# Splitting the last experts' first weights in the router, and a new order on VectorE in layer 1 attention

### What does this kernel compute?

```python
# layer 1 attention, x = layernorm(h)
qkv = (x @ W_qkv).reshape(b, n, 3, H, DH)
...
kv = jnp.einsum('bhnm,bhnd->bhmd', k_p, v)       # k_p, q_p = phi(k), phi(q)
out = jnp.einsum('bhnm,bhmd->bhnd', q_p, kv)
...
out = out / (normalizer + 1e-06)
...
x_attn = x_attn @ W_proj + b_proj
y = x + x_attn
...
return (y - mu) * jax.lax.rsqrt(var + LN_EPS) * gamma + beta
# the last layer
expert_in = jnp.einsum('bsec,bsd->becd', dispatch, normed)
h = jax.nn.relu(jnp.einsum('becd,edf->becf', expert_in, wi))
expert_out = jnp.einsum('becf,efd->becd', h, wo)
```

### What was edited?

In `stage_l1_attention` VectorE computes the first statistics and the first norm of batch b+2 at the start of step b instead of at the end of step b-1, with the copy of `aT` between the two:

```diff
                 for b in range(B):
                     if b >= 1:
+                        if b + 2 < B:
+                            first_statistics(b + 2)
                         copy_aT(b - 1)
+                        if b + 2 < B:
+                            first_norm(b + 2)
                         add_attended(b - 1)
...
                     attended(b)
-                    if b + 3 < B:
-                        first_statistics(b + 3)
-                        first_norm(b + 3)
```

```diff
+                for g in range(2):
+                    sp.dma_start(w1[:, g, 0], w1_d[g][0:P]).then_inc(s_nw[g], 16)
+                    sp.dma_start(w1[0:HALF, g, 1], w1_d[g][P:D]).then_inc(s_nw[g], 16)
+                    sp.dma_start(w1[HALF:P, g, 1], w1_d[g][P:D]).then_inc(s_nw[g], 16)
...
                     if inside(i + 2):
                         norm(i + 2)
+                    if i in (0, 1):
+                        act.wait_ge(s_nw[i], 48)
+                        act.activation(w1h[:, i], w1[:, i], ACT.Copy).then_inc(s_nh, 1)
...
+                def low_weights(g):
+                    dve.wait_ge(s_nh, g + 1)
+                    c.mark(dve.tensor_tensor(w1l[:, g, 0], w1[:, g, 0], w1h[:, g, 0].bitcast(F32), ALU.subtract))
+                    c.mark(dve.tensor_tensor(w1l[0:HALF, g, 1], w1[0:HALF, g, 1], w1h[0:HALF, g, 1].bitcast(F32),
+                                             ALU.subtract))
+
                 dve.memset(ones[:], 1.0).then_inc(s_ones, 1)
+                c.link(dve.memset(w1l[HALF:P, :, 1].bitcast(F32), 0.0))
...
                     if inside(i):
                         place(i)
+                    if i in (1, 2):
+                        low_weights(i - 1)
+                c.wait()
```

In the expert stage (`FIRST` is 2 in the last layer and 0 elsewhere):

```diff
-                    if g >= 2:
-                        sp.wait_ge(s_wl, g - 1)
-                        sp.wait_ge(s_wm, g - 1)
...
+                    if g >= 2 + FIRST:
+                        sp.wait_ge(s_wl, g - 1 - FIRST)
+                        sp.wait_ge(s_wm, g - 1 - FIRST)
+                    if g >= FIRST:
...
-                    pe.wait_ge(s_wl, g + 1)
-                    pe.wait_ge(s_wm, g + 1)
+                    if g >= FIRST:
+                        pe.wait_ge(s_wl, g + 1 - FIRST)
+                        pe.wait_ge(s_wm, g + 1 - FIRST)
...
                 def low_w1(g):
+                    if g < FIRST:
+                        return
                     u = g % 2
-                    dve.wait_ge(s_wh, g + 1)
+                    dve.wait_ge(s_wh, g + 1 - FIRST)
```

More of the change, by code:

```diff
@@ L3045, in top1, with expert_stage @@
     c.link(dve.reciprocal(prob[:], prob[:]))
-def expert_stage(nc, A, name, xs_d, ys_d, w1_d, w2_d, b1_d, b2_d, func, NG, TG, eid_d=None, add=None, rows_out=None):
+def expert_stage(nc, A, name, xs_d, ys_d, w1_d, w2_d, b1_d, b2_d, func, NG, TG, eid_d=None, add=None, rows_out=None, ready=None):
     F, C = 768, 6
@@ L3057, in expert_stage @@
     NX, NR = 3, 4
+    FIRST = 2 if ready else 0
     biased, E = b1_d is not None, w1_d.shape[0]
@@ L3061, in expert_stage @@
         eid = st.sb("eid", [1, NG], I32)
-        w1 = st.sb("w1", [P, 2, KC, F])
-        w1h, w1l = (st.sb(n, [P, 2, KC, F], F32R) for n in ("w1h", "w1l"))
+        if ready:
+            w1, w1h, w1l = ready
+        else:
+            w1 = st.sb("w1", [P, 2, KC, F])
+            w1h, w1l = (st.sb(n, [P, 2, KC, F], F32R) for n in ("w1h", "w1l"))
         w2 = st.sb("w2", [P, NX, C, D])
@@ L3106, in load_weights @@
                     u = g % 2
-                    if g >= 2:
-                        sp.wait_ge(s_wl, g - 1)
-                        sp.wait_ge(s_wm, g - 1)
-                    sp.dma_start(w1[:, u, 0], w1_d[e][0:P]).then_inc(s_w1[u], 16)
-                    sp.dma_start(w1[0:HALF, u, 1], w1_d[e][P:D]).then_inc(s_w1[u], 16)
-                    sp.dma_start(w1[HALF:P, u, 1], w1_d[e][P:D]).then_inc(s_w1[u], 16)
+                    if g >= 2 + FIRST:
+                        sp.wait_ge(s_wl, g - 1 - FIRST)
+                        sp.wait_ge(s_wm, g - 1 - FIRST)
+                    if g >= FIRST:
+                        sp.dma_start(w1[:, u, 0], w1_d[e][0:P]).then_inc(s_w1[u], 16)
+                        sp.dma_start(w1[0:HALF, u, 1], w1_d[e][P:D]).then_inc(s_w1[u], 16)
+                        sp.dma_start(w1[HALF:P, u, 1], w1_d[e][P:D]).then_inc(s_w1[u], 16)
                     u = g % NX
@@ L3174, in _ @@
                     pool.tensor_copy(x[:, g % NX, :, D:2 * P], x[:, g % NX, :, P:D]).then_inc(s_xd, 1)
[L3175 to L3180, removed]
+                    if g >= FIRST:
+                        pool.wait_ge(s_w1[u], ((g - FIRST) // 2 + 1) * 48)
+                        if g >= 2:
+                            pool.wait_ge(s_h, (g - 1) * C)
+                        c.link(pool.tensor_copy(w1h[:, u], w1[:, u]))
+                        pool.sem_inc(s_wh, 1)
+                        pool.tensor_tensor(w1l[:, u, 0], w1[:, u, 0], w1h[:, u, 0].bitcast(F32),
+                                           ALU.subtract).then_inc(s_wl, 1)
                     if rows_out is not None and g >= 3:
@@ L3233, in _ @@
                 pe.wait_ge(s_ident, 1)
-                pe.wait_ge(s_zero, 1)
+                if not ready:
+                    pe.wait_ge(s_zero, 1)
                 turn(0)
@@ L3325, in put_out @@
                     dve.scalar_tensor_tensor(o[:, u], o[:, u], prob[:, g:g + 1], res[:, u], ALU.mult, ALU.add).then_inc(s_o, 1)
-                dve.memset(w1l[HALF:P, :, 1].bitcast(F32), 0.0).then_inc(s_zero, 1)
+                if not ready:
+                    dve.memset(w1l[HALF:P, :, 1].bitcast(F32), 0.0).then_inc(s_zero, 1)
                 low_w1(0)
@@ L3756, in _, with switch_router_stage @@
                 dve.sem_inc(s_fin, 1)
-def switch_router_stage(nc, A, ys_d, xs_d, res, slot, h_out):
+def switch_router_stage(nc, A, ys_d, xs_d, res, slot, h_out, ready, w1_d):
     E, CAP = 16, 64
     NY, NZ = 3, 3
+    HALF = D - P
+    w1, w1h, w1l = ready
     with ExitStack() as ctx:
@@ L3792, in switch_router_stage @@
         s_g = [st.sem(f"g{u}") for u in range(NY)]
+        s_nw = [st.sem(f"nw{g}") for g in range(2)]
+        s_nh = st.sem("nh")
         s_put, s_hout = ([st.sem(f"{n}{u}") for u in range(NZ)] for n in ("put", "hout"))
@@ L4034, in stage_l3 @@
                      ACT.Gelu, NG3, TG3, eid_d=eid)
-        switch_router_stage(nc, A, ys3, A["d_l4_xs"], res, slot, h_out)
-        expert_stage(nc, A, "l4m", A["d_l4_xs"][0:E4 * TG4 * P], None, A["L3_ffn_wi"], A["L3_ffn_wo"], None, None, ACT.Relu,
-                     E4, TG4, rows_out=h_out)
+        with nc.sbuf_tensor("l4_w1", [P, 2, KC, 768], F32) as w1, nc.sbuf_tensor("l4_w1h", [P, 2, KC, 768], F32R) as w1h, \
+                nc.sbuf_tensor("l4_w1l", [P, 2, KC, 768], F32R) as w1l:
+            ready = (w1, w1h, w1l)
+            switch_router_stage(nc, A, ys3, A["d_l4_xs"], res, slot, h_out, ready, A["L3_ffn_wi"])
+            expert_stage(nc, A, "l4m", A["d_l4_xs"][0:E4 * TG4 * P], None, A["L3_ffn_wi"], A["L3_ffn_wo"], None, None, ACT.Relu,
+                         E4, TG4, rows_out=h_out, ready=ready)
 def stage_l0(nc, A, _, h_out):
```

### Where does the old version spend its time?

One profiled execution on the slowest core, in us unless ns is written; L12 is line 12 of the kernel. 1 busy time (PEld: TensorE's weight loads), 2 busy tenths in 40 slices (PEclk: granted clock), 3 DMA queues, 4 the chain that ended last, 5 costly groups with the idle time before them and its releaser, 6 DMA issues. The chain is left out here.

```text
span 4028.6 us, 54266 instructions
## 1 busy us (share of the span) xinstructions
PE 3272.3 (81%) x17970; PEld 2431.2 (60%) x17970; DVE 2408.0 (60%) x5510; ACT 1784.1 (44%) x3665; POOL 1964.1 (49%) x2808
## 2 busy tenths in 40 slices
PE   4630599999997669969998899999997765977798
PEld 3530355555554658858887455555556665977697
DVE  5679458888886955544444577777762385227221
ACT  2689248888887822312221333333322231432222
POOL 5538247777775544411212465555543133546443
PEclk8555699999998989969998899999998865995899
DMA  4210311111102210031411010010005302853542
GB/s 106 56 28 13 89 25 25 25 25 25 25 17 75 64 52 25 9 86 57 153 32 33 16 23 18 18 18 18 13 9 155 91 28 78 230 167 106 165 140 78
DMA packets 290996, 243.20 MB, mean 60 GB/s; under 512 B 135884, under 2 KB 252643, under 8 KB 290154
## 3 DMA queue, kind: packets, MB, share of 16 engines
q1 hardware_dynamic: 250928, 189.16, 17.3%
q10 hardware_dynamic: 26992, 26.02, 2.1%
q0 software_dynamic: 12800, 24.55, 2.1%
HBM read 157.17 MB, written 85.87 MB: 60 GB/s over the span
## 5 line engine op out<-in xcount | busy, mean ns | idle before, releaser
L741 ACT ACTIVATE l0a_junk<-l0a_ax,l0a_mid 128x768 bf16<-128x768 f32 x448 | 414.7, 927 | 108.6 <-POOL l0a_mid L401 91.6
L1460 ACT ACTIVATE l2a_prob<-l2a_ps_s 128x512 f32<-128x512 f32 x384 | 208.7, 595 | 422.5 <-PE l2a_ps_s L1336 422.5
L892 DVE TENSOR_SCALAR_CACHE_REDUCE l0a_junk<-l0a_ax,l0a_mid 128x768 bf16<-128x768 f32 x320 | 313.0, 1008 | 31.0 <-POOL l0a_mid L401 23.3
L1209 POOL TENSOR_TENSOR l2a_total<-l2a_total,l2a_prob 128x512 f32<-128x512 f32 x192 | 240.9, 1278 | 151.1 <-ACT l2a_prob L1460 151.1
L1509 DVE TENSOR_REDUCE l2a_nmax<-l2a_ps_m 128x1 fp32r<-128x512 f32 x384 | 244.0, 677 | 84.5 <-PE l2a_ps_m L1315 83.5
L859 DVE TENSOR_REDUCE l0a_nmax<-l0a_ps_m 128x2 fp32r<-128x1024 f32 x192 | 234.2, 1220 | 56.9 <-PE l0a_ps_m L541 56.9
L573 PE MATMUL l0a_ps_o<-l0a_prob,l0a_v 128*64 128x512 f32 x768 | 212.6, 633 | 39.6 <-ACT l0a_outT L729 39.6
L376 POOL TENSOR_TENSOR l0a_total<-l0a_total,l0a_prob 128x1024 f32<-128x1024 f32 x96 | 228.0, 2375 | 15.6 <-ACT l0a_prob L722 15.1
L722 ACT ACTIVATE l0a_prob<-l0a_ps_s 128x1024 f32<-128x1024 f32 x192 | 193.7, 1009 | 68.1 <-PE l0a_ps_s L562 68.1
L1209 POOL TENSOR_TENSOR l2a_total<-l2a_prob 128x512 f32<-128x512 f32 x96 | 120.8, 1279 | 185.9 <-ACT l2a_prob L1460 185.9
L1348 PE MATMUL l2a_ps_o<-l2a_prob,l2a_v 128*64 128x512 f32 x768 | 206.5, 617 | 1.3 <-DVE l2a_att L1525 1.0
(11 more groups left out here) (749 smaller groups left out, 9612.9 us busy)
## 6 DMA issues: line engine op xcount, KB each, us to landing
l3m_w<-in_L_attn_W_dram SPq DMA_DIRECT2D x24, 576.0 KB, 4.1
d_l_xs<-l1f_zeros ACTq DMA_DIRECT2D x1, 12352.0 KB, 39.5
d_l0a_att<-l0a_o SPq DMA_DIRECT2D x7, 1536.0 KB, 5.4
l3m_w<-in_L_attn_W_dram SPq DMA_DIRECT2D x24, 384.0 KB, 4.4
l3m_w<-in_L_attn_W_dram SPq DMA_DIRECT2D x48, 192.0 KB, 5.3
l4m_w<-in_L_ffn_wo_dram SPq DMA_DIRECT2D x16, 576.0 KB, 3.9
l4m_rt<-d_l_xs SPq DMA_DIRECT2D x16, 388.0 KB, 4.7
l0a_shift<-l0a_nmax SPq DMA_DIRECT2D x384, 0.5 KB, 2.0
```

Source lines behind the costliest of these rows:

```text
L741: return act.activation(junk[:, t], ax[:, b % 2, t, :], ACT.Sign, bias=mid[:, b % 2, t:t + 1], scale=-1.0, accum_out=cnt[:, b % 2, t:t + 1])
L892: return dve.tensor_scalar(junk[:, t], ax[:, b % 2, t, :], mid[:, b % 2, t:t + 1], None, ALU.is_ge, ALU.add, accum_out=cnt[:, b % 2, t:t + 1])
L1209: pool.tensor_tensor(to, pr[:, 0, :] if k == 1 else to, pr[:, k, :], ALU.add).then_inc(s_sum, 1)
L1460: act.activation(prob[:, j % 2, head, t, :], ps_s[:, head], ACT.Exp).then_inc(s_p, 1)
```

### How fast was the old version?

| | before |
|---|---|
| time, median of 3 runs | 4044.79 us (4040.0 to 4048.97) |
| profiled execution: time / span | 4030.71 us / 4028.6 us |
| mean granted TensorE clock | 0.873 of full speed |
| busy in the span: TensorE matmul / VectorE / ScalarE / GpSimd | 81% / 60% / 44% / 49% |

### Faster or slower?

About level: a run takes 0.32% less time than it did.

| | before | after |
|---|---|---|
| time, median of 18 runs each | 4040.86 us (4030.18 to 4056.93) | 4028.04 us (4014.6 to 4039.74) |
| ratio, 95% interval | | 0.9968 (0.9956 to 0.9979) |
| profiled execution, span | 4028.6 us | 4032.6 us |
| mean granted clock in the profiled execution | 0.873 | 0.868 |
| first l1a input transfer to first l1f one | 322.6 us | 323.6 us |

The kernel is 0.32% faster, 12.8 us by the medians and 8.5 to 17.8 us by the interval. The one profiled execution of after is 4 us longer than that of before. The two spans therefore don't show what the change is worth; what follows compares waits and steps inside them. A wait or a step of one trace is one reading and has no interval of its own.

What follows compares the result with a forecast made beforehand. The prediction took TensorE to pace layer 1 attention's batches and VectorE to be nearly always busy in the router; 4044.8 - 14 - 2.3 + 3.8 + 0.5 = 4032.8, rounded to 4033 us, range 4024 to 4041 us.

Steps and rivals of the forecast that it cites:

- The wait turns into time one for one: Layer 1 attention: the aT copy starts 2.8 us sooner in five of eight batches, 14 us less.
- The head of the last stage: Last stage: with weights ready, the first product waits only for the chain of x and starts 2.3 us sooner.
- VectorE's four subtractions in the router: Router: four subtractions of about 0.95 us on nearly always busy VectorE add 3.8 us to its path.
- The 1.6 MB of weights may also hold up that gather, for which I take 0.5 us.: Router: the early weight transfers may delay the first gather, taken as 0.5 us.
- The half of the change in the last layer: Router and last stage: weights prepared early lose 2 us, from 2.3 gained against 3.8 and 0.5 paid.
- The route to the other side: Attention's freed time becomes another wait; router pays 3.8 us and some 3 us for gathers: 4049 us; slower by over 0.2%: 0.06.

### Why was the prediction right, and which term was not?

The forecast was 4033 us within 4024 to 4041, faster; measured were 4028.04 us, 12.8 us under before. Of the 5 us between 4033 and 4028.04, 3.9 come from the starting point: the forecast subtracted its 11.8 us from 4044.8 us, the median of 3 executions, and 18 executions of the same kernel gave 4040.86 us.

**The main cause.** The kernel is faster because, in five batches of layer 1 attention, VectorE now copies aT (the transposed attention result) ahead of the norm of a later batch, so that TensorE's output projection hardly waits for it any more. In the traces that wait fell from 17.5 us in all to 2.5 us. The new attention order put alone into the old kernel gave 4018.57 us, a ratio of 0.9945 (0.9925 to 0.9966). The preparation of the last stage's weights put in alone gave 1.0003 (0.9985 to 1.0021), no gain.

**The wait turns into time one for one: right at equal clock.** The forecast took 2.8 us in each of five steps, 14 us. A kernel that has the new order in three of the five steps and the old one in the other two shows both in one trace: at a granted clock of 0.90 to 0.91 a step took 36.73 us with the old and 33.65 us with the new one, 3.1 us less; TensorE was busy 33.48 and 33.42 us in them. So TensorE paces the step, and no other engine took over the wait. The norm fits into VectorE's wait for the projection, of which 0.21 us is left of 1.73. Five times 3.0 us is 15 us, a little above the term. The five steps of whole traces, where the clock differs too, sum to 180.4 and 180.0 us in the two traces with the old order and to 167.6, 169.1 and 170.8 us in the three with the new one, 9 to 13 us less. A line fitted through 70 executions, which takes out their mean clock, puts the new order alone at 14.4 us (standard error 1.5). So 14 us was about right, and the runs don't settle on which side it errs. The Trainium skill gives the general rule ("Perfetto Trace Analysis", section "Optimization Strategies"): where the matmul engine idles for another one, work on the engine that blocks it. The traces agree with it: TensorE's idle time per step fell from 3.2 us to 0.2 us.

**The head of the last stage: right.** With the weights already split, the stage's first product was forecast to wait only for its input x and to start 2.3 us sooner. It started 8.4 us after the stage's first transfer instead of 10.7 us, 2.3 us sooner.

**VectorE's four subtractions in the router: right.** These make the low parts of the weights. They were put at 3.8 us, all of it added to the router's time. VectorE opens each batch of the router with a sum; these sums slipped by 1.75 us across the first pair and 2.05 us across the second, 3.8 us together.

**The step that failed: "The 1.6 MB of weights may also hold up that gather, for which I take 0.5 us."** The gather, which fetches the rows of the router's first batch, cost VectorE's path 3.25 us. The first sum of the router starts 11.6 us after VectorE's first memset instead of 7.4 us, as the longest gather transfer takes 5.6 us to land instead of 3.5; 0.9 us of the 4.1 us fell into a wait that VectorE had anyway, for the roots from GpSimd (2.69 us before, 1.80 us after). With the weight transfers issued only after the first gathered batch was taken in, that start went back to 7.5 us, so the transfers are the cause. But then they held up the second gather by 1.93 us, and the router shrank by only 1.1 us, to 142.5 us. The weights were issued by SyncE and the gathers by GpSimd, so a different issuing engine was no protection. The Trainium skill states a reason ("DMA: Bandwidth & Descriptors", section "Issuing engines are not separate DMA queues"): transfers started by SyncE and by GpSimd run on the same 16 DMA engines and interleave. The 5.6 us instead of 3.5 us fit that, but no run here tells the shared engines from another shared part of the path. The half of the change in the last layer therefore loses 3.25 + 3.8 - 2.3 = 4.75 us and not 2.0 us. By the lengths of the two stages it lost 4.3 us in the trace of the whole change and 5.6 us in that of the weights alone.

**The sum.** With the measured terms: -15 + 4.75, about -10 us, where the medians say -12.8 us and the interval -17.8 to -8.5 us. That -12.8 us lies so near the forecast's -11.8 us is in part luck. With the measured gather and its other terms as they were, the forecast would have been -9 us, almost at the edge of the interval. The attention's part is measured only to between 9 and 15 us by steps, so the runs don't say what made up for the gather.

**The route to the other side** was that the freed time turns into another wait, while the router pays its full 3.8 us and some 3 us for delayed gathers. The second half of it came true (3.8 and 3.25 us), the first did not in the five steps. In the one profiled execution of after a sixth step, whose work is unchanged, took 43.44 us instead of 32.57 us, but a step of 39.78 us at a clock of 0.76 stands in the same place in the kernel with the old attention order too, so the new order isn't needed for it. With the attention order alone that step took 32.57 us, as before.

### What carries over to other kernels?

When the pacing engine waits for a short copy, look at what stands ahead of that copy in the other engine's program order, and whether it can go into a gap that this engine has anyway right after. Prefetching into an earlier stage is not free there: price the transfers against that stage's own first loads, and the preparation against the engine that paces it; here 2.3 us were gained at the target and 7 us paid at the source, and the kernel without this half has the lowest median of all (4018.57 us). Compare steps at equal granted clock before trusting the span of a single profile.

### What did the runs show of the hardware?

- The time of one unchanged program varies together with its mean granted clock by more than this change is worth. In 23 executions of the same kernel before, the times run from 4023.45 us at a mean clock of 0.874 to 4052.34 us at 0.867.
- TensorE can be granted the lower level for a long stretch in which it is recorded busy throughout: some 24 us in the trace of after (1707 to 1731 us), beginning within 2 us of the end of a wait of 2.1 us. In the kernel with the old attention order the same wait (2.1 us, for the same tile) stands in the step that took 39.78 us; in the kernels before and with the attention's order alone it did not occur in that step, and it took 32.57 us in both. But the wait alone doesn't explain the stretch. In the kernel before, a longer wait (the 3.2 us for aT) was followed by about 3 us at the lower level (first four rows). With the weights' transfers issued later, the same step had no such wait, and TensorE was still granted 0.50 for some 13 us, recorded busy in all of the 28 us before (last three rows, of that kernel):

```profile
1623.00:1626.00 3.00, 1.17 (x20) 0.64 (x16) 1.72 (x7) 1.76 (x4) 1.02 (x1) 1.00 0.02 5
1626.00:1629.00 3.00, 1.59 (x10) 1.59 (x11) 1.22 (x1) 0.30 (x1) 0.00 (x0) 1.00 0.00 0
1629.00:1632.00 3.00, 3.00 (x11) 2.81 (x11) 1.22 (x3) 0.00 (x0) 0.00 (x0) 0.52 0.00 0
1632.00:1635.00 3.00, 3.00 (x19) 2.60 (x17) 2.28 (x10) 1.83 (x4) 1.27 (x2) 0.91 0.00 0
...
1704.00:1707.00 3.00, 3.00 (x31) 2.82 (x33) 0.14 (x1) 0.98 (x2) 0.00 (x0) 1.00 0.00 0
1707.00:1710.00 3.00, 3.00 (x26) 2.87 (x23) 0.91 (x3) 0.98 (x2) 0.00 (x0) 0.75 0.00 0
1710.00:1713.00 3.00, 3.00 (x19) 2.71 (x19) 0.00 (x0) 0.47 (x2) 0.00 (x0) 0.50 0.00 0
```

  The columns are the stretch, its us, busy us and instructions of PE, PEld, DVE, ACT and POOL, the granted clock, the DMA share and GB/s. What decides when the clock falls and when it comes back was not tested.
- In the five changed steps TensorE's busy time summed to 164.2 and 165.3 us in the two traces with the old order and to 166.4, 168.4 and 170.0 us in the three with the new one. So 1 to 6 of the 15 us may be given back through the clock when TensorE idles less. Five traces are too few to show it, and it stays open.
